# Probability-times-V sums of every block in two steps of 256 queries, one pair of tiles later

### What is the reference?

```python
x = x + attention(layernorm(x))            # 16 heads of 8 channels, softmax over 512 keys
x = x + experts(layernorm(x))              # 8 experts, top 1; an expert takes tokens in order up to its capacity,
                                           # counted over all eight sequences
x = x + attention1(layernorm(x))           # softmax(k q^T * scale) v, 16 heads
x = x + fp4_ffn(layernorm(x))              # blocks of 16 rounded to FP4, silu(gate) * up, down

# attention, for one head
attn = softmax(einsum('nd,md->nm', q * SCALE, k), axis=-1)
out  = einsum('nm,md->nd', attn, v)
```

### What was edited?

Before, a block's sums are made for all 512 queries in one step, three steps after the block's last pair of transposed scores was issued, as long as scores are still being made; only where they are not (the end of a stretch) are they made for 256 queries in each of two steps two apart. Now every block is made in two halves, and both come two steps (one pair) later than the halves did. The turn of a group (`o`) and what follows from it move four steps later, the router's pieces and some others up to six steps, and the experts' first layer two to eight steps.

```diff
-PVLAG = 2
+PVLAG = 4
...
-    (15, "negsplit"), (19, "neg"), (44, "o"), (46, "osum"), (48, "oscale"))] + [(98, ("oback",)), (100, ("proj",))]
+    (15, "negsplit"), (19, "neg"), (48, "o"), (50, "osum"), (52, "oscale"))] + [(102, ("oback",)), (104, ("proj",))]
...
-EXPERTS += [(U * (2 + e // 4) + (6, 26, 43, 57)[e % 4], ("h", e)) for e in range(E)]
-YSTEP = (U * 4 + 6, U * 4 + 43, (LAST - 1) * U + 101, (LAST - 1) * U + 101)
+EXPERTS += [(U * (2 + e // 4) + (14, 28, 45, 59)[e % 4], ("h", e)) for e in range(E)]
+YSTEP = (U * 4 + 6, U * 4 + 43, (LAST - 1) * U + 107, (LAST - 1) * U + 107)
...
     for half in range(2):
         at = tile_at(step, LAG + PVLAG + 2 * half)
         if at and at[1] % HG == HG - 1:
-            whole = tile_at(step - 2 * half, 0) is not None
-            if not (whole and half):
-                found.append((at[0], at[1] // HG, slice(HALF * half, T if whole else HALF * (half + 1))))
+            found.append((at[0], at[1] // HG, slice(HALF * half, HALF * (half + 1))))
     return found
```

More of the change, by code:

```diff
@@ L64 @@
 ] + [(-33 + 7 * g, ("rows", g)) for g in range(G)]
-ROUTE = [(102, ("stats", 2)), (104, ("ln", 2)), (113, ("xT", 2)), (117, ("logits",)), (119, ("top",)),
-         (121, ("argmax",)), (123, ("tally",))]
-EXPERTS = [(122, ("gate",)), (124, ("maskT",)), (124, ("xg",)), (128, ("xgT",))]
-EXPERTS += [(U * (2 + e // 4) + (6, 26, 43, 57)[e % 4], ("h", e)) for e in range(E)]
-YSTEP = (U * 4 + 6, U * 4 + 43, (LAST - 1) * U + 101, (LAST - 1) * U + 101)
+ROUTE = [(108, ("stats", 2)), (110, ("ln", 2)), (119, ("xT", 2)), (123, ("logits",)), (125, ("top",)),
+         (127, ("argmax",)), (129, ("tally",))]
+EXPERTS = [(128, ("gate",)), (130, ("maskT",)), (130, ("xg",)), (134, ("xgT",))]
+EXPERTS += [(U * (2 + e // 4) + (14, 28, 45, 59)[e % 4], ("h", e)) for e in range(E)]
+YSTEP = (U * 4 + 6, U * 4 + 43, (LAST - 1) * U + 107, (LAST - 1) * U + 107)
 EXPERTS += [(YSTEP[t], ("y", t)) for t in range(NT)]
@@ L88 @@
 ]
-WEIGHTS = [(65, ("wscale",)), (67, ("wval",)), (78, ("wmagic",)), (80, ("wround",)), (103, ("wT", 0)), (118, ("wT", 1)),
-           (122, ("wT", 2))]
+WEIGHTS = [(65, ("wscale",)), (67, ("wval",)), (78, ("wmagic",)), (80, ("wround",)), (109, ("wT", 0)), (124, ("wT", 1)),
+           (128, ("wT", 2))]
 LATER = [(22, ("loads", 0)), (38, ("loads", 1)), (U + 6, ("biases", 0)), (2 * U + 6, ("biases", 1)),
@@ L101 @@
     OWN: [(-57, ("warm", 14, "consts")), (-23, ("warm", 30, "v"))],
-    LAST - 1: [(99, ("warm", 5, "turned")), (112, ("warm", 4, "rstd2")), (114, ("warm", 3, "xn2")),
-               (118, ("warm", 5, "logits"))],
+    LAST - 1: [(99, ("warm", 5, "turned")), (118, ("warm", 4, "rstd2")), (120, ("warm", 3, "xn2")),
+               (124, ("warm", 5, "logits"))],
     LAST: [(-59, ("warm", 7, "count")), (-43, ("warm", 5, "stats1")), (-39, ("warm", 4, "rstd1")),
```

### Where does the old version spend its time?

One profiled execution on the slowest core, in us unless ns is written; L12 is line 12 of the kernel. 1 busy time (PEld: TensorE's weight loads), 2 busy tenths in 40 slices (PEclk: granted clock), 3 DMA queues, 4 the chain that ended last, 5 costly groups with the idle time before them and its releaser, 6 DMA issues.

```text
span 586.6 us, 9999 instructions; the slowest of 8 cores (582.7 to 586.6 us)
## 1 busy us (share of the span) xinstructions
PE 473.5 (81%) x3133; PEld 159.1 (27%) x3133; DVE 462.2 (79%) x772; ACT 361.7 (62%) x690; POOL 180.9 (31%) x319
## 2 busy tenths in 40 slices
PE   5988688878898989888898788877887944778685
PEld 2422122322332232324223222311222610112243
DVE  6698698988889799888989898999992548791566
ACT  2127587778777878676787688677687120578111
POOL 7163035325332630353164136300316130000013
PEclk8899899999999999999999899999999995799989
DMA  1324301320131033012212300310000014000000
GB/s 36 86 48 134 77 20 24 66 51 2 31 69 40 1 66 74 2 29 62 50 39 48 69 23 19 71 32 3 2 1 3 1 26 92 2 2 2 1 1 18
DMA packets 24914, 20.85 MB, mean 36 GB/s; under 512 B 7512, under 2 KB 22432, under 8 KB 24864
## 3 DMA queue, kind: packets, MB, share of 16 engines
q1 hardware_dynamic: 24864, 20.23, 14.9%
HBM read 4.43 MB, written 0.26 MB: 8 GB/s over the span
## 4 chain that ended last, share of the span: by engine, by line
PE 50%; DVE 12%; ACT 11%; SPq 10%; issue 10%; DMA 4%; POOLq 2%; POOL 0%; DVEq 0%; ACTq 0%
PE ps_pv L937 19%; PE ps_ring L923 11%; ACT prob L770 10%; PE ps_s L904 7%; DVE negmax L1109 5%; SPq L636 5%; DMA qkx<-negT 4%; SPq L650 3%; PE ps_ring L978 3%; PE ps_pv L864 2%; PE ps_ring L1019 1%; SPq L639 1%; DVE stats L1128 1%; DVE pv_turned L1147 1%; PE ps_ring L1026 1%
## 5 line engine op out<-in xcount | busy, mean ns | idle before, releaser
L770 ACT ACTIVATE prob<-ps_ring 128x512 f32<-128x512 f32 x576 | 312.5, 594 | 103.7 <-PE ps_ring L923 96.5
L1109 DVE TENSOR_REDUCE negmax<-ps_s 128x2 f32<-128x1024 f32 x288 | 341.4, 1206 | 39.7 <-PE ps_s L904 38.0
L937 PE MATMUL ps_pv<-prob,vx 128*32 128x512 f32 (+1 forms) x1264 | 158.2, 573 | 4.3 <-ACT prob L770 1.2
L923 PE MATMUL ps_ring<-qkx 64*128 64x512 bf16 x576 | 112.8, 383 | 57.6 <-ACT prob L770 45.3
L904 PE MATMUL ps_s<-qkx 64*128 64x512 bf16 x576 | 115.8, 399 | 23.0 <-DVE negmax L1109 15.5
L904 PEld LDWEIGHTS ps_s<-qkx 64*128 64x128 bf16 x576 | 27.9, 94 | 150.7 <-issue 79.3
L481 POOL TENSOR_TENSOR negparts<-negmax,one 128x16 bf16<-128x16 f32 x36 | 8.0, 222 | 193.1 <-DVE negmax L1109 193.0
L923 PEld LDWEIGHTS ps_ring<-qkx 64*128 64x128 bf16 x576 | 33.7, 94 | 113.3 <-issue 89.9
L864 PE MATMUL ps_pv<-zeros,identb 128*128 128x512 bf16 x168 | 46.1, 409 | 13.9 <-POOL identb L668 2.6
L1147 DVE STREAM_TRANSPOSE pv_turned<-ps_pv 128x512 f32<-128x512 f32 x36 | 25.7, 713 | 36.6 <-PE ps_pv L937 34.9
L706 POOL TENSOR_SCALAR var_eps<-moments 128x4 f32<-128x4 f32 x18 | 4.2, 235 | 121.5 <-DVE moments L1135 121.5
(11 more groups left out here) (197 smaller groups left out, 393.5 us busy)
## 6 DMA issues: line engine op xcount, KB each, us to landing
qkx<-parts SPq DMA_DIRECT2D x216, 64.0 KB, 2.0
qkx<-negT SPq DMA_DIRECT2D x144, 3.0 KB
x_before<-in_x SPq DMA_DIRECT2D x8, 256.0 KB, 2.9
w_sb<-in_w SPq DMA_DIRECT2D x2, 512.0 KB
qkx<-zeros SPq DMA_DIRECT2D x28, 32.0 KB, 1.9
out<-prob SPq DMA_DIRECT2D x2, 128.0 KB, 1.7
raw<-in_wd SPq DMA_DIRECT2D x1, 176.0 KB, 2.5
wv<-in_wv SPq DMA_DIRECT2D x2, 64.0 KB, 3.0
```

The costliest lines, as they stand in the source:

```text
L770: sc.activation(prob[:, b % P_RING, hh, :], ps_side[bank], ACT.Exp).then_inc(copied[bank], 1)
L923: te.matmul(ps_side[bank], kx[slot][rows, h2, P * kt:P * (kt + 1)], qx[slot][rows, h2, :], start=True, stop=True).then_inc(filled[bank], 1)
L937: last = te.matmul(ps_pv[32 * hh:32 * (hh + 1), cols], vx[unit % 2][:, kt, HG * g + hh, :], prob[:, b % P_RING, hh, cols], start=(kt == co ...
L1109: ve.tensor_reduce(negmax[:, unit % 2, u + 1 - PAIR:u + 1], ps_s[pair_place(unit, u)][:], X, ALU.max, negate=True).then_inc(max_done, 1)
```

### How long did it take before?

| what | value |
|---|---|
| median of 3 runs | 588.23 us |
| the profiled execution, its own time | 588.52 us |
| its span on the slowest core | 586.6 us |
| TensorE matmul busy | 473.5 us (81%) |
| VectorE busy | 462.2 us (79%) |
| ScalarE busy | 361.7 us (62%) |
| GpSimd busy | 180.9 us (31%) |
| chain that ended last | TensorE 50%, VectorE 12%, ScalarE 11% |
| in it: PV sums (L937) | 19% |
| in it: transposed scores (L923) | 11% |
| in it: exponentials (L770) | 10% |

### What was predicted before the run?

TensorE's order sets the pace, with VectorE nearest its limit; 2 to 2.7 us less VectorE wait a sequence gives 17 to 23 us, taken as 15, so 573 us, range 560 to 588.

### What happened to the run time?

The edit cost 4.9% of the run time.

The kernel with the change takes 617.3 us (median of 4 runs, 616.56 to 618.66) against 588.68 us before on the same chip: a ratio of 1.0494, with a 95% interval of 1.0475 to 1.0513. It is slower by 28.6 us.

The account below looks back on a forecast made before the run.

Parts of the forecast that it names:

- The halves of the PV sums: Steady stretch: half-column pieces of 0.64 us each, a pair later, cut VectorE's wait by 2 to 2.7 us a sequence.
- gives back 15 us: Whole kernel: 17 to 23 us won over eight sequences and the overlapped part of the ninth, taken as 15.
- The two waits of VectorE that the prediction counted: Steady stretch: 13.1 us for scores and 3.2 for sums, 16.3 in 4.06 sequences; half to two thirds put to PV.
- TensorE's work for unchanged: Steady stretch: TensorE's columns, and VectorE's and ScalarE's work, were said to stay as they are.
- Its reason for taking 15 us and not 17 to 23: Transfers of the negated maxima get less time before they are needed, so 15 us was taken.
- the strongest way to the other side: Sums' turn two steps, not four, before the next group: TensorE waits about 1.9 us at 36 turns; slower had 0.18.
- A third of the wait's upper bound: If a third of TensorE's waits at 36 turns reached the end beyond what is won: about 594 us.
- the sum for the other side: Time if a third of the turn waits reached the end beyond what is won: about 594 us.

### Why was the prediction wrong?

**The main cause.** The prediction, 573 us, weighed the PV sums and left the rest of the diff at no cost, without a reason. That is the step that failed: the time was lost in that rest. The change puts the router's layer norm six steps later, right ahead of the split of the third group's negated maxima in GpSimd's queue (the split cuts the maxima into the parts that TensorE turns for the transposed scores). The split starts 4.3 us after its last input is there (before 0.24 us), and TensorE, which takes its instructions in order, stands before the turn of those parts, 2.1 to 3.4 us in each of seven sequences and 24.0 us in all (before 0.9 us). Meanwhile VectorE gets no scores: its wait for them rose from 38.0 to 67.5 us, and the time by 28.6 us. With the norm put four steps earlier and the bias sum behind the split, and everything else of the change kept, the kernel took 592.5 us, 5.2 us above before: some 23 of the 28.6 us came back, and the wait fell from 24.0 to 2.0 us. The kernel before with the router's pieces alone moved, and what follows from them, took 634.0 us, with a wait of 25.4 us for GpSimd.

**The halves of the PV sums: the mechanism was right, and its size nearly.** The prediction said that a piece of sums in two halves, a pair later, lets the next scores through, and that VectorE then waits less, which gives back 15 us. With the router on the steps of before, and four steps left between a group's last sums and the next group's first (for which one block in four stays whole), the kernel took 575.7 us against 587.3: 11.6 us won. The two waits of VectorE that the prediction counted, for scores and for the sums, fell there from 4.0 to 2.3 us a sequence (9.7 us in a stretch of 212 us with 134 reduces, 32 a sequence). The prediction held TensorE's work for unchanged; in the timelines the next scores start 0.57 us behind each half, 1.14 us a block, where a whole block took 1.00, and that is paid inside the 11.6. Its reason for taking 15 us and not 17 to 23, a longer wait for the transferred maxima, did not show: 11.0 us there, 11.4 before. With blocks whole again at the change's steps the kernel took 649.1 us, 61.8 us above before where the change is 28.6.

**The turn: its price was named, and set to zero in the sum.** In the change a group's last sums and the next group's first stand two steps apart, where it was four; the turn of the bank by VectorE lies between, one step before those first sums where it was three. The prediction gave TensorE's wait at each of 36 turns as about 1.9 us, and as the strongest way to the other side. The PV part alone, with two steps as in the change, took 588.1 us; with four, 575.7. So those two steps cost 12.4 us, with a wait of 22.8 us, and ate the gain of the halves. A third of the wait's upper bound (36 x 1.9 = 68 us, so 23 us) would have been too much, and zero was far too little: the turn alone takes the prediction from faster to the same. (With that third and the 15 us won, the sum for the other side comes to 596 us and not to the 594 that it states.)

**The other moved pieces cost too.** The change with the norm early and four steps for the turn took 588.8 us; with the router's logits two steps earlier as well, 579.2. There VectorE had waited 18.9 us for logits, which TensorE made only behind a wait for the transferred maxima and an expert's first layer; afterwards it was 3.4 us. With these three placements mended the change takes 1.3% less than the kernel before (ratio 0.9872, interval 0.9846 to 0.9898).

**The ledger.** Against the kernel before, measured beside each: the halves with room for the turn, 11.6 us less; with the change's short turn, 0.9 us more; with the other pieces at the change's steps as well, 28.6 us more; and with the norm put early again, 5.2 us more. These parts are not independent: the moved router costs 46.7 us with whole blocks, and with the other moved pieces 27.7 us on the halves.

**The clock followed the stalls.** In the kernel with the change the granted clock was 1.00 in the 4 us that hold one of the waits for GpSimd, and 0.64 and 0.79 in the two stretches of 3 us behind it; TensorE had stood still for 3.35 us. Windows of after (us, PE, PEld, DVE, ACT, POOL, clock, DMA, GB/s):

```profile
295.00:299.00 4.00, 0.68 (x10) 0.16 (x8) 1.42 (x3) 1.09 (x2) 3.12 (x6) 1.00 0.27 62
299.00:302.00 3.00, 2.96 (x21) 0.70 (x25) 1.92 (x2) 1.63 (x4) 0.00 (x0) 0.64 0.01 2
302.00:305.00 3.00, 3.00 (x28) 1.20 (x20) 1.58 (x2) 2.19 (x5) 0.00 (x0) 0.79 0.19 41
```

Behind each of the seven such waits between 110 and 460 us a stretch of 3 us shows 0.50 to 0.71; with the norm early, none between 135 and 390 us shows a fall. So a stall is paid again in slower matmuls. Sixteen matmuls of the experts' second layer, in the same kernel, took 2.05 us at 1.00, and 3.39 us behind another stall of TensorE, of 1.67 us, in a stretch (286 to 289 us) whose mean was 0.53:

```profile
254.08 2.05 PE L1023 MATMUL ps_ring<-w_sb,hidden 128*128 128x128 f32 x16
...
285.75 3.39 PE L1023 MATMUL ps_ring<-w_sb,hidden 128*128 128x128 f32 x16
```

The Trainium skill, "TensorE: Matmul & The Clock Gate", lists in the section "What's actually happening" two states of the clock, 2.4 GHz and 1.2 GHz; by these, 0.64 is a mix of both. The trace agrees as far as its 1.00 is the one and its lowest stretches, at 0.50, are the other. The prediction had no term for the clock. TensorE was busy 500.9 us in the change and 491.0 with the norm early, with the same matmuls; what part of the 23 us those 9.9 us make was not measured apart.

### What carries over to other kernels?

A diff that makes one stage later also moves what hangs on it; go through each moved piece on each engine that takes its instructions in order, ask what now stands directly behind it there and who waits for that, and give it a term in the sum. When work is cut finer and put later, count the steps left between its last use of a buffer and the next writer's wait: here two steps in place of four cost 12.4 us, about as much as the cut had won. And ask of a stall on TensorE what clock the matmuls behind it get.

### What did the runs show that was not expected?

VectorE's scaling of a turned group (`o_sb`) took 20.8 us for 36 instructions in the change and 11.1 us before, with the same shapes: some of them took longer. Two rows of the change's timeline:

```profile
265.84 1.16 POOL L480 TENSOR_TENSOR qk_rest<-qk_f,parts 128x512 f32<-128x512 f32 x1 [0.16 <-issue]
...
265.92 1.23 DVE L1153 TENSOR_TENSOR o_sb<-pv_turned,rsum 128x128 f32<-128x128 f32 x1
```

Beside a subtraction of GpSimd of 1.16 us it took 1.23 us, and ended 0.15 us behind it (0.14 us in a second place, at 326.43 us); with GpSimd idle, at 252.73 us, it took 0.27 us. The Trainium skill, "GPSIMD Engine Reference", section "Specifications", says that GpSimd shares its interfaces to SBUF with VectorE, with contention for VectorE instructions in a 2-port mode or with two SBUF inputs; this one has two (`pv_turned` and `rsum`), and the trace agrees. With the norm early and four steps for the turn the same 36 took 13.9 us.
